# Layer one of a two-layer kernel: the transposes of the experts' units issued ahead of the next unit's first up projection

## The chip, the cores and the metric

One core of a Trainium2 chip runs the whole program. The metric is device time in microseconds (us) of one execution, as the median of three executions. A core has five engines that each work through a queue of their own in order and meet only at semaphores: TensorE (PE in the profile), VectorE (DVE), ScalarE (ACT), GpSimd (POOL) and SyncE (SP, which issues the DMAs).

## The reference, cut to what matters

Eight sequences of 256 tokens with 256 features pass through two layers. Layer zero is a linear attention with a gate; the change doesn't touch it. In layer one each sequence is normalised, goes through causal attention with 16 heads of 16, and beside it through a mixture of nine experts (eight routed, two chosen per token, and one shared), whose output gates the attention's.

```python
    xn = _layernorm(x, axis=-1)
    s = _L1_attn_ref(xn, ...)          # softmax(q k^T) v, 16 heads, then Wo
    g = _silu(_L1_ffn_ref(xn, ...))    # per expert: silu(rin @ w1.T) * (rin @ w3.T), then @ w2.T
    x = x + s * g
```

## The kernel before

Layer one goes sequence by sequence. The program of every engine is written by hand as `prologue`, then `body(0)`, a hardware loop over `body(1)` to `body(6)`, `body(7)` and a tail. A body has 16 slots `n`, one per attention head, and the order inside a slot is the order of the calls in `body`. What an engine does is fixed by that order and by the waits at the head of each call.

The experts' hidden layer is cut into 6 units `u` (2 blocks of 128 tokens, times 3 groups of 3 experts, so 384 columns). Unit `u` has the slots `2u` and `2u+1`. What happens to it, with the lines of the profile:

- TensorE, slot `2u`: `up(u, 0)`, six matmuls of 384 columns into bank 7 (L1711 to L1713).
- ScalarE, slot `2u`: `tanhs(u)` on bank 7 (L1638).
- VectorE, slot `2u`: `hidden_tanh(u)` writes `tu` (L1449).
- TensorE, slot `2u+1`: `up(u, 1)`, six matmuls into bank 6. It waits for `h_copied` of unit `u-1`, which is when bank 6 is free again.
- VectorE, slot `2u+1`: `hidden(u)`, three products into `hh` (L1457), which read bank 6 and raise `h_done`.
- TensorE, slot `2u+2`: `turn_hidden(u)`, three transposes of `hh` into bank 6 (L1836). It waits for `h_done`.
- ScalarE and VectorE, slot `2u+2`: `copy_hidden(u)` (L1645), and then `low_hidden(u)` (L1465), which raises `h_copied`.

Beside it runs the attention. Each slot has on TensorE a `turn(n)`, three transposes of one head's probabilities (L1784). Even slots also have `scores(n+2)` for two heads (L1774), and every fourth slot from 6 on a `product` (L1801) for four heads. VectorE has `head_max` (L1423, L1425) in every slot, and in even slots `copy_turn(n)` (L1431), which takes `turn(n)` out of bank 4. ScalarE has `exps` (L1620, L1622) in every slot and `copy_turn` in odd ones (L1628).

VectorE's order in an even slot `n = 2u` is: `head_max(n+2)`, `low_hidden(u-1)`, `copy_turn(n)`, then what belongs to other sequences or to the sums, and last `hidden_tanh(u)`. Those other steps are `layer0_branch` (L1366) in slot 2, `finish` (L1479, L1485) in slot 4, `moments` (L1375 to L1381) in slot 6, `centre` (L1387) in slot 8 and `invert_sums` (L1439) in slot 10. In an odd slot it is `head_max(n+2)`, `hidden(u)`. ScalarE's order in an even slot is `copy_hidden(u-1)`, `exps(n+2)`, `tanhs(u)`. Slot 12 brings the next sequence's `high_x` and `low_x` (L1601, L1392) and its projections. The branch, the moments, the centring and these projections are missing in `body(7)`, and `finish` is missing in `body(0)`.

Of the kernel before, what the change touches and what calls it, by code (L numbers as in the profile page):

```python
# [52 lines left out]
UNITS = BT * (EX // EG)  # L53
# [3 lines left out]
def wait(eng, sem, value):  # L57

    if isinstance(value, int) and value <= 0:
        return  # L60
    eng.wait_ge(sem, value)
# [976 lines left out]
def score_bank(n):  # L1038


    return 1 + (1 if n == SLOTS - 1 else n % 3)


def score_bank_before(n):

    return {0: -4, 1: -1, 2: -2, SLOTS - 1: SLOTS - 3}.get(n, n - 3)


def layer_one(nc, bank, x, xn, acc, g16, ident, identb, ones, wqkv, wqkv_in, wo_d, bq_d, bk_d, bv_d, bo_d,
# [659 lines left out]
    def _(pe):  # L1709
# [12 lines left out]
        def turn_x(b):  # L1722
            wait(pe, xn_done, BT * b)

            wait(pe, s1_done, b - 1)
            for m in range(BT):
                for c in range(CH):
                    last = pe.transpose(bank[0][:, c * SEQ + m * P:c * SEQ + (m + 1) * P],
                                        xn[:, m, c * P:(c + 1) * P], ident[:])
            last.then_inc(xT_done, 1)  # L1730
# [30 lines left out]
        def scores(b, n):  # L1761


            if n % HH == 0:
                pe.wait_ge(q_done, 2 * b + n // HH + 1)
                pe.wait_ge(k_done, 2 * b + n // HH + 1)
            for m in (n, n + 1):
                wait(pe, max_done, SLOTS * b + score_bank_before(m) + 1)
            for to, keys, tokens, first in ((slice(0, 2 * P), slice(0, SEQ), slice(P, SEQ), True),
                                            (slice(2 * P, 3 * P), slice(0, P), slice(0, P), False)):  # L1770
                for m in (n, n + 1):
                    h = ORDER[m]
                    c, r = h // HH, slice(32 * (h % HH // 2), 32 * (h % HH // 2) + 32)
                    part = pe.matmul(bank[score_bank(m)][:, to], qm[r, h % 2, c, tokens], kT[r, c, keys],  # L1774
                                     start=first, stop=not first)
                    if not first:
                        part.then_inc(scored, 1)

        def turn(b, n):
            pe.wait_ge(exp_done, SLOTS * b + n + 1)  # L1780
            wait(pe, turn_copied, SLOTS * b + n)

            for to, block in ((0, 2), (1, 0), (2, 1)):
                last = pe.transpose(bank[4][:, to * P:(to + 1) * P], prob[:, n % 4, block * P:(block + 1) * P],  # L1784
                                    ident[:])
            last.then_inc(turned, 1)

        def product(b, n):

            pe.wait_ge(turn_copied, SLOTS * b + n + 4)  # L1790
            if n == 0:
                pe.wait_ge(v_read, 2 * b + 2)

                wait(pe, oS_done, b)
            if n == HH:
                pe.wait_ge(v_late_done, b + 1)
            for key in range(2):
                for i in range(4):
                    h = ORDER[n + i]
                    c, r = h // HH, slice(32 * (h % HH // 2), 32 * (h % HH // 2) + 32)  # L1800
                    last = pe.matmul(bank[5][r, c * SEQ + key * P:(c + 1) * SEQ], vm[:, key, h // 2, h % 2, :],  # L1801
                                     probT[:, (n + i) % RING, 2 * key * P:(2 + key) * P],
                                     start=(h % 2 == 0 and key == 0), stop=(h % 2 == 1 and key == 1))
            if n == SLOTS - 4:
                last.then_inc(pv_done, 1)

        def up(b, u, i):
            t, g = unit(u)
            if i == 0:

                if u:
                    pe.wait_ge(tu_done, UNITS * b + u)
                else:
                    pe.wait_ge(q_done, 2 * b + 2)
                    pe.wait_ge(k_done, 2 * b + 2)
            else:

                if u:
                    pe.wait_ge(h_copied, UNITS * b + u)
                else:  # L1820
                    pe.wait_ge(v_read, 2 * b + 2)
                    pe.wait_ge(en_done, 2 * b + 2)
                    wait(pe, gy_done, b)
            if isinstance(b, int) and b == 0 and u < EX // EG:

                pe.wait_ge(w13_split, u + 1)
            for c in range(CH):
                s = slice(t * P, (t + 1) * P)
                last = three(bank[7 - i][:, 0:GE], xh[:, c, s], xl[:, c, s],
                             w13_hi[:, g, c, i, :], w13_lo[:, g, c, i, :], c == 0, c == CH - 1)  # L1830
            last.then_inc(w3_done if i else w1_done, 1)

        def turn_hidden(b, u):
            pe.wait_ge(h_done, UNITS * b + u + 1)
            for e in range(EG):
                last = pe.transpose(bank[6][:, e * P:(e + 1) * P], hh[:, e * P:(e + 1) * P], ident[:])  # L1836
            last.then_inc(h_turned, 1)

        def experts_sum(b, t, last):
            pe.wait_ge(h_copied, UNITS * b + UNITS)  # L1840
            if isinstance(b, int) and b == 0:
                pe.wait_ge(w2_split, 1)
            if t == 0 and not last:

                pe.wait_ge(v_read, 2 * b + 4)
                pe.wait_ge(en_done, 2 * b + 4)
            for e in range(EX):
                last = three(bank[6][:, t * HID:(t + 1) * HID], hT_hi[:, t, e, :], hT_lo[:, t, e, :],
                             w2_hi[:, e, :], w2_lo[:, e, :], e == 0, e == EX - 1)
            if t == BT - 1:  # L1850
                last.then_inc(y_done, 1)

        def turn_sums(b):
            pe.wait_ge(rsum_done, 2 * b + 2)
            if isinstance(b, int) and b == BATCHES - 1:

                pe.wait_ge(s1_done, b)
            else:
                pe.wait_ge(v_read, 2 * b + 3)
                pe.wait_ge(en_done, 2 * b + 3)  # L1860
            for m in range(BT):
                for c in range(CH):
                    last = pe.transpose(bank[0][:, c * SEQ + m * P:c * SEQ + (m + 1) * P],
                                        rsum[:, m, c * HH:(c + 1) * HH, :].rearrange("p h d -> p (h d)"), ident[:])
            last.then_inc(rsum_turned, 1)

        def project_out(b):
            if isinstance(b, int) and b == 0:
                pe.wait_ge(w2_in, 48)
            pe.wait_ge(oT_done, b + 1)  # L1870
            for t in range(BT):
                for c in range(CH):
                    last = pe.matmul(bank[0][:, t * HID:(t + 1) * HID], oT[:, c, t * P:(t + 1) * P], wo[:, c, :],  # L1873
                                     start=(c == 0), stop=(c == CH - 1))
            last.then_inc(wo_done, 1)
# [15 lines left out]
        def body(b, first=False, last=False):  # L1891
            for n in range(SLOTS):
                if n % 2 == 0:
                    if n + 2 < SLOTS:
                        scores(b, n + 2)
                    elif not last:
                        scores(b + 1, n + 2 - SLOTS)
                if n % 2 == 0 and n // 2 < UNITS:
                    up(b, n // 2, 0)
                if n % 2 == 0 and 1 <= n // 2 <= UNITS:  # L1900
                    turn_hidden(b, n // 2 - 1)
                if n % 4 == 2 and n >= 6:
                    product(b, n - 6)
                if n % 2 == 1 and n // 2 < UNITS:
                    up(b, n // 2, 1)
                turn(b, n)
                if n == 11 and not last:
                    turn_x(b + 1)
                if n == 0 and not first:
                    turn_sums(b - 1)  # L1910
                if n == 1 and not first:
                    project_out(b - 1)
                if n in (14, 15):
                    experts_sum(b, n - 14, last)
                if not last:
                    if n == 12:
                        project_qk(b + 1, 0)
                        project_v(b + 1, 0)
                    if n == 13:
                        project_v(b + 1, 1)  # L1920
                        project_qk(b + 1, 1)
            product(b, SLOTS - 4)

        def tail(b):
            turn_sums(b)
            project_out(b)

        program(pe, prologue, body, tail)
    ctx.close()

# [53 lines left out]
```

## Time and profile before

| | us |
|---|---|
| median of 3 executions | 1123.49 |
| lowest and highest | 1123.39 and 1124.07 |
| the profiled execution | 1120.47 |
| its span | 1118.8 |
| TensorE busy | 1057.5 (95% of the span) |
| VectorE busy | 731.7 (65%) |
| ScalarE busy | 590.1 (53%) |
| POOL busy | 315.3 (28%) |

Layer one starts near 690 us of the span. Its body takes some 50.6 us for each of the six sequences in the loop. In the timeline an engine's idle time stands in brackets behind the instruction that ended it, with what released it.

### The profile page before, as it was taken

The page shows a single profiled execution, that of the slowest core. Times are in us where ns is not written, and L with a number is a line of the kernel's source. Part 1 is how long each engine was busy: PE and PEld are TensorE (multiplying, and loading weights), DVE is VectorE, ACT ScalarE, POOL GpSimd, SP SyncE. Part 2 cuts the span into 40 slices and gives each one's busy share as a digit, 9 for nine tenths or more (in the row PEclk, how much of TensorE's full clock was granted, in tenths as well). Part 3 has the DMA queues.
Part 4 walks back from the last instruction along what each step waited for, and adds up shares of the span by engine and source line. Part 5 has one row for each costly group of instructions (what it writes and reads, how often), then busy time and mean ns, then how long its engine had stood idle before and what let it go on. Part 6 is the DMA issues. An engine that isn't in the chain of part 4 may idle for free. (4 is left out here: it accounts for less than half of the span.)

```text
span 1118.8 us, 24795 instructions
## 1 busy us (share of the span) xinstructions
PE 1057.5 (95%) x8372; PEld 896.6 (80%) x8373; DVE 731.7 (65%) x2397; ACT 590.1 (53%) x1427; POOL 315.3 (28%) x321
## 2 busy tenths in 40 slices
PE   5999999999999999999999997789999999999996
PEld 4888888888888888888888886677778787878875
DVE  6866666656656656656657556776676767676763
ACT  7555545545445545545455443555555646565563
POOL 6323324324314324323333324421011101011000
PEclk9999999999999999999999999899999999999999
DMA  6001001001001001001000002100000000000000
GB/s 208 2 1 42 8 1 47 0 0 47 0 0 47 0 0 47 0 0 47 0 0 1 1 1 98 50 1 10 2 9 0 9 0 9 0 9 9 0 11 10
DMA packets 10445, 20.46 MB, mean 18 GB/s; under 512 B 1312, under 2 KB 7328, under 8 KB 10400
## 3 DMA queue, kind: packets, MB, share of 16 engines
q1 hardware_dynamic: 10400, 19.88, 5.1%
q8 instruction: 26, 0.43, 0.2%
q14 instruction: 19, 0.16, 0.0%
HBM read 17.78 MB, written 2.10 MB: 18 GB/s over the span
## 5 line engine op out<-in xcount | busy, mean ns | idle before, releaser
L458 POOL TENSOR_TENSOR gated_lo<-gated,gated_hi 128x512 fp32r<-128x512 f32 x64 | 82.9, 1295 | 357.6 <-ACT gated_hi L562 357.6
L837 PE MATMUL bank<-xn_hi,w_hi 128*128 128x512 f32 x380 | 155.8, 410 | 0.9 <-ACT q L517 0.9
L837 PE MATMUL bank<-xn_lo,w_hi 128*128 128x512 f32 x380 | 149.2, 393 | 0.0
L837 PE MATMUL bank<-xn_hi,w_lo 128*128 128x512 f32 x380 | 148.3, 390 | 0.0
L643 DVE SCALAR_TENSOR_TENSOR gated<-th,bank 128x512 f32<-128x512 f32 x64 | 44.0, 687 | 128.0 <-ACT sq L567 123.6
L1620 ACT ACTIVATE prob<-prob,nmax 128x256 f32<-128x256 f32 x128 | 64.8, 506 | 117.1 <-DVE nmax L1425 116.4
L653 DVE TENSOR_TENSOR acc<-bank,acc 128x512 f32<-128x512 f32 x128 | 88.1, 689 | 42.1 <-PE bank L973 42.1
L623 DVE TENSOR_TENSOR aw<-bank,decay 128x256 f32<-128x256 f32 x256 | 106.4, 416 | 0.0
L926 PE MATMUL bank<-aw,v 128*64 128x256 f32 (+1 forms) x1024 | 97.3, 332 | 0.0
L630 DVE TENSOR_TENSOR q_lo<-q,q_hi 128x512 fp32r<-128x512 f32 x64 | 52.3, 817 | 64.8 <-ACT q_hi L521 64.7
L1711 PE MATMUL bank<-w_hi,xh 128*128 128x384 f32 x192 | 75.1, 391 | 19.9 <-DVE hT_lo L1465 19.2
L926 PEld LDWEIGHTS bank<-aw,v 128*64 128x64 f32 x1024 | 63.4, 136 | 26.9 <-issue 0.2
L837 PEld LDWEIGHTS bank<-xn_hi,w_hi 128*128 128x128 f32 x380 | 71.2, 187 | 16.9 <-ACT q L517 1.7
L837 PEld LDWEIGHTS bank<-xn_hi,w_lo 128*128 128x128 f32 x380 | 71.4, 188 | 15.9
L466 POOL TENSOR_TENSOR ssq<-ssq,sq 128x512 f32<-128x512 f32 x64 | 83.4, 1303 | 0.0
L543 ACT ACTIVATE v<-bank 128x512 f32<-128x512 f32 x64 | 38.2, 597 | 81.2 <-PE bank L889 81.2
L837 PEld LDWEIGHTS bank<-xn_lo,w_hi 128*128 128x128 f32 x380 | 71.4, 188 | 10.2
L973 PE MATMUL bank<-wo_hi,gated_hi 128*128 128x256 f32 x256 | 72.9, 285 | 2.3 <-POOL gated_lo L458 1.8
L907 PE MATMUL bank<-q_hi,k_hi 64*128 64x256 f32 (+1 forms) x512 | 74.6, 287 | 0.0
L889 PE MATMUL bank<-w_hi,xn_hi 128*128 128x256 f32 x256 | 73.6, 288 | 0.0
L517 ACT ACTIVATE q<-bank 128x512 f32<-128x512 f32 x64 | 38.4, 600 | 66.9 <-PE bank L837 64.4
L889 PE MATMUL bank<-w_lo,xn_hi 128*128 128x256 f32 x256 | 72.4, 283 | 0.0
(228 smaller groups left out, 3002.2 us busy)
## 6 DMA issues: line engine op xcount, KB each, us to landing
w_stage<-in_w SPq DMA_DIRECT2D x16, 640.5 KB, 4.6
w<-in_w SPq DMA_DIRECT2D x3, 768.0 KB, 6.5
x<-in_x SPq DMA_DIRECT2D x4, 512.0 KB, 5.8
out<-xo SPq DMA_DIRECT2D x8, 256.0 KB, 2.1
w<-in_w SPq DMA_DIRECT2D x1, 1152.0 KB, 10.1
wqkv<-in_wqkv SPq DMA_DIRECT2D x1, 776.0 KB, 9.7
w_out<-in_wo SPq DMA_DIRECT2D x1, 256.0 KB, 9.9
w_sc<-in_ffn_sc SPq DMA_DIRECT2D x1, 128.0 KB, 8.6
```

What stands on the lines that cost most here:

```text
L458: pool.tensor_tensor(gated_lo[:, s % 2, :], gated[:], gated_hi[:, s % 2, :].bitcast(F32), ALU.subtract).then_inc(gated_split, 1)
L466: pool.tensor_tensor(ssq[:, g * GROUP:(g + 1) * GROUP], ssq[:, g * GROUP:(g + 1) * GROUP], sq[:], ALU.add).then_inc(ssq_added, 1)
L623: dve.tensor_tensor(aw[:, j, 0:2 * P], bank[SCORE[j]][:, 0:2 * P], decay[:, head, :], ALU.mult)
L630: dve.tensor_tensor(q_lo[:], q[:], q_hi[:].bitcast(F32), ALU.subtract).then_inc(q_low, 1)
L653: dve.tensor_tensor(part, out[:], part, ALU.add).then_inc(acc_done, 1)
L837: last = pe.matmul(out, a[:, i, c, cols], b[:, c, toks], start=(c == 0 and a is w_hi and b is xn_hi), stop=(c == CH - 1 and a is w_lo))
L889: last = pe.matmul(bank[1 - i][:, m * 2 * P:(m + 1) * 2 * P], a[:, c, toks], b[:, :, c, 2 * P:3 * P], start=(c == 0 and a is xn_hi and b i ...
L907: part = pe.matmul(bank[SCORE[2 * b + h]][:, o:o + n], a[rows(h), keys:keys + P], m[rows(h), queries], start=(a is k_hi and m is q_hi), st ...
L926: last = pe.matmul(out, v[:, s // 2 % 2, 2 * b + tile, s % 2, r], cols, start=(tile == 0), stop=(tile == 1))
L973: last = pe.matmul(out[:, m * HID:(m + 1) * HID], a[:, s % 2, toks], b[i][:], start=(a is gated_hi and b is wo_hi), stop=(a is gated_lo))
L1620: act.activation(prob[:, n % 4, 0:2 * P], s[:, 0:2 * P], ACT.Exp, bias=nmax[:, n, 1:2], scale=-1.0, accum_out=sums[:, 1, h:h + 1])
L1711: pe.matmul(out, a_hi, b_hi, start=first, stop=False)
```

## The change

In even slots `turn_hidden` of the unit before is called ahead of `up` of this unit, and so ahead of its waits and of its six matmuls. Nothing is added or removed, and the programs of the other four engines stay as they are.

```diff
@@ -1895,10 +1895,10 @@
                         scores(b, n + 2)
                     elif not last:
                         scores(b + 1, n + 2 - SLOTS)
+                if n % 2 == 0 and 1 <= n // 2 <= UNITS:
+                    turn_hidden(b, n // 2 - 1)
                 if n % 2 == 0 and n // 2 < UNITS:
                     up(b, n // 2, 0)
-                if n % 2 == 0 and 1 <= n // 2 <= UNITS:
-                    turn_hidden(b, n // 2 - 1)
                 if n % 4 == 2 and n >= 6:
                     product(b, n - 6)
                 if n % 2 == 1 and n // 2 < UNITS:
```

TensorE's queue in slot 4 of the loop's body, before: from the last scores to the first matmul of slot 5. `w13` are the up weights and `xh`, `xl` the two parts of the normalised input.

```order
L1774 MATMUL bank2<-kT,qm 128x128
L1812 REGISTER_ALU
L1711 MATMUL bank7<-w13_hi,xh 128x384
L1712 MATMUL bank7<-w13_lo,xh 128x384
L1713 MATMUL bank7<-w13_hi,xl 128x384
L1711 MATMUL bank7<-w13_hi,xh 128x384
L1712 MATMUL bank7<-w13_lo,xh 128x384
L1713 MATMUL bank7<-w13_hi,xl 128x384
L1836 MATMUL bank6<-ident,hh 128x128 x3
L1784 MATMUL bank4<-ident,prob 128x128 x3
L1711 MATMUL bank6<-w13_hi,xh 128x384
```

The same place in the changed kernel:

```order
L1774 MATMUL bank2<-kT,qm 128x128
L1834 REGISTER_ALU
L1836 MATMUL bank6<-ident,hh 128x128 x3
L1711 MATMUL bank7<-w13_hi,xh 128x384
L1712 MATMUL bank7<-w13_lo,xh 128x384
L1713 MATMUL bank7<-w13_hi,xl 128x384
L1711 MATMUL bank7<-w13_hi,xh 128x384
L1712 MATMUL bank7<-w13_lo,xh 128x384
L1713 MATMUL bank7<-w13_hi,xl 128x384
L1784 MATMUL bank4<-ident,prob 128x128 x3
L1711 MATMUL bank6<-w13_hi,xh 128x384
```

The three transposes of `hh` moved ahead of six matmuls into bank 7, so that these six now stand behind the wait for `hh`. The transposes of `prob` stay where they were.

TensorE's queue in slot 6 of the loop's body, before, where a product (`probT`, `vm`) comes in:

```order
L1713 MATMUL bank7<-w13_hi,xl 128x384
L1836 MATMUL bank6<-ident,hh 128x128 x3
L1801 MATMUL bank5<-probT,vm 32x256 x4
L1801 MATMUL bank5<-probT,vm 32x128 x4
L1784 MATMUL bank4<-ident,prob 128x128 x3
```

And in the changed kernel:

```order
L1834 REGISTER_ALU
L1836 MATMUL bank6<-ident,hh 128x128 x3
L1711 MATMUL bank7<-w13_hi,xh 128x384
L1712 MATMUL bank7<-w13_lo,xh 128x384
L1713 MATMUL bank7<-w13_hi,xl 128x384
L1711 MATMUL bank7<-w13_hi,xh 128x384
L1712 MATMUL bank7<-w13_lo,xh 128x384
L1713 MATMUL bank7<-w13_hi,xl 128x384
L1801 MATMUL bank5<-probT,vm 32x256 x4
L1801 MATMUL bank5<-probT,vm 32x128 x4
L1784 MATMUL bank4<-ident,prob 128x128 x3
```

Between the transposes of `hh` and those of `prob` stood the product alone; now the six matmuls stand there too.

## Rows read from the trace of the kernel before

**Rows 1.** The page's costliest groups: busy, mean ns, idle before and its releaser

```profile
L1711 PE MATMUL bank<-w_hi,xh 128*128 128x384 f32 x192 | 75.1, 391 | 19.9 <-DVE hT_lo L1465 19.2
```

**Rows 2.** Windows: length, busy PE, PEld, DVE, ACT, POOL, clock, DMA, GB/s

```profile
713.00:715.00 2.00, 2.00 (x10) 1.81 (x7) 2.00 (x14) 1.27 (x5) 0.00 (x0) 0.50 0.00 0
...
811.27:861.89 50.62, 47.37 (x375) 39.82 (x372) 35.94 (x167) 28.42 (x104) 6.58 (x13) 1.00 0.01 5
```

**Rows 3.** Timeline (start, duration, engine, what), `turn(1)` of `body(0)`

```profile
711.38 0.52 PE L1784 MATMUL bank<-ident,prob 128*128 128x128 f32 x3 [4.49 <-DVE probT L1431]
```

**Rows 4.** Timeline, slots 2 and 3 of the body in rows 2

```profile
816.44 0.92 PE L1774 MATMUL bank<-kT,qm 32*128 32x256 f32 x8
...
817.29 0.45 PE L1711 MATMUL bank<-w_hi,xh 128*128 128x384 f32 x1
...
818.45 0.49 PE L1836 MATMUL bank<-ident,hh 128*128 128x128 f32 x3
818.77 0.49 PE L1784 MATMUL bank<-ident,prob 128*128 128x128 f32 x3
...
818.97 0.49 ACT L1645 ACTIVATE hT_hi<-bank 128x384 fp32r<-128x384 f32 x1 [2.40 <-PE bank L1836]
...
819.49 0.56 DVE L1465 TENSOR_TENSOR hT_lo<-bank,hT_hi 128x384 fp32r<-128x384 f32 x1 [1.45 <-ACT hT_hi L1645]
...
819.97 0.55 DVE L1431 COPY probT<-bank 128x384 f32<-128x384 f32 x1
...
821.22 0.55 DVE L1449 SCALAR_TENSOR_TENSOR tu<-th,bank 128x384 f32<-128x384 f32 x1
...
822.25 0.86 DVE L1457 SCALAR_TENSOR_TENSOR hh<-tu,half_s,bank 128x128 f32<-128x128 f32 x3
```

**Rows 5.** Timeline, slots 4 and 5

```profile
825.22 0.55 DVE L1431 COPY probT<-bank 128x384 f32<-128x384 f32 x1
...
825.36 0.44 PE L1711 MATMUL bank<-w_hi,xh 128*128 128x384 f32 x1 [0.84 <-DVE hT_lo L1465]
...
827.17 0.55 DVE L1449 SCALAR_TENSOR_TENSOR tu<-th,bank 128x384 f32<-128x384 f32 x1
...
828.19 0.86 DVE L1457 SCALAR_TENSOR_TENSOR hh<-tu,half_s,bank 128x128 f32<-128x128 f32 x3
```

**Rows 6.** Timeline, slots 6 and 7

```profile
829.11 0.55 PE L1836 MATMUL bank<-ident,hh 128*128 128x128 f32 x3
...
829.59 0.86 PE L1801 MATMUL bank<-probT,vm 128*32 128x256 f32 x16
...
830.38 0.55 PE L1784 MATMUL bank<-ident,prob 128*128 128x128 f32 x3
...
830.96 0.87 ACT L1638 ACTIVATE th<-bank,half_s 128x128 f32<-128x128 f32 x3
830.96 0.56 DVE L1431 COPY probT<-bank 128x384 f32<-128x384 f32 x1 [0.18 <-PE bank L1784]
...
832.62 0.56 DVE L1449 SCALAR_TENSOR_TENSOR tu<-th,bank 128x384 f32<-128x384 f32 x1
...
833.66 0.86 DVE L1457 SCALAR_TENSOR_TENSOR hh<-tu,half_s,bank 128x128 f32<-128x128 f32 x3
```

**Rows 7.** Timeline, slots 8 and 9

```profile
836.16 0.55 DVE L1431 COPY probT<-bank 128x384 f32<-128x384 f32 x1
...
838.36 0.86 DVE L1457 SCALAR_TENSOR_TENSOR hh<-tu,half_s,bank 128x128 f32<-128x128 f32 x3
```

**Rows 8.** Timeline, slots 10 to 12

```profile
841.67 0.56 DVE L1431 COPY probT<-bank 128x384 f32<-128x384 f32 x1 [0.19 <-PE bank L1784]
...
842.57 0.56 DVE L1449 SCALAR_TENSOR_TENSOR tu<-th,bank 128x384 f32<-128x384 f32 x1 [0.18 <-ACT th L1638]
...
843.60 0.86 DVE L1457 SCALAR_TENSOR_TENSOR hh<-tu,half_s,bank 128x128 f32<-128x128 f32 x3
...
846.42 0.38 PE L1711 MATMUL bank<-xh,wqkv_hi 128*128 128x256 f32 x1 [0.68 <-DVE xl L1392]
```

## The prediction, written before the changed kernel ran

> **What bounds the kernel now.** I read the page's costliest groups first, for the idle time in front of TensorE, which is 95% busy. The largest wait in layer one stands before the up projections: 19.2 us for `hT_lo` [rows 1], the copy that frees bank 6. Then the busy times of one loop body [rows 2]: 50.62 us long, TensorE busy 47.37, its clock at 1.00, that is 2.4 GHz. So 3.25 us per body is all that any new order on TensorE could win, some 26 us over eight bodies. Then the timeline of that body, slot by slot, for what is late where. The reader is to follow one moment, which I call H(u): three products of `hidden(u)` are done and its transposes may start. In slot 6 these transposes did wait: `hh` began at 828.19 and took 0.86 [rows 5], the transposes began at 829.11 [rows 6], so H lies 0.92 behind the start of `hh`. That puts H(1) to H(5) before at 823.17, 829.11, 834.58, 839.28 and 844.52 [rows 4 to 8].
>
> **What the change does.** It adds no instruction. In each of five slots per body (2 to 10; slot 12 has no up projection) the transposes of `hh` no longer have six matmuls ahead of them, and the six matmuls have the wait for H ahead of them. Two things follow, with opposite signs.
>
> The gain: after the transposes go ScalarE's and VectorE's copies, and then bank 6 is free. Transposes to ScalarE's copy is 0.52, that to VectorE's copy 0.52 [rows 4]. With the matmuls behind the transposes instead of ahead, these copies run under 1.16 us of matmuls (817.29 to 818.45) and the 0.84 us waits [rows 5] go.
>
> The loss: `turn(n)` now comes a whole up projection later as seen from H. VectorE's `copy_turn(n)` waits for it, VectorE's `tu` is queued behind that copy and behind the step between them, the next `hh` behind `tu`, and the next H closes the circle. Before, the six matmuls stood ahead of the transposes, beside VectorE's `hidden`, and were no part of this circle. I now walk it.
>
> Terms. Scores take 0.85 to the next group, the six matmuls 1.16, the transposes 0.32 in a running queue [rows 4]. After a wait the transposes took 0.48 to the product [rows 6], of which a part is the gap before any product, so I take 0.38 to the matmuls after a wait. Matmuls to product I take 1.26, as that gap of 0.10 stays there. Product to `turn` is 0.79; `turn` to VectorE's copy is 0.58 behind a product [rows 6], and 0.52 elsewhere, like the transposes in rows 4. From `tu` to `hh` is 1.02 to 1.04, and 0.92 more is H.
>
> Slot 2. `hidden(0)` is long done, so the transposes run at 817.29 at once, and `turn(2)` is again at 818.77, since the order inside is all that changed. `copy_turn(2)` can start at 819.29 and no longer waits behind `low_hidden` (819.49 to 819.97 [rows 4]). From the copy to `tu` is 1.25, from there to `hh` 1.03. H(1) is 819.29 + 1.25 + 1.03 + 0.92 = 822.49, or 0.68 earlier than before.
>
> Slot 4. H(1) to H(2): 0.38 + 1.16 + 0.52 to the copy, 1.95 from the copy to `tu`, 1.02, 0.92 [rows 5], together 5.95. Before it was 5.94. No change, and the 0.68 is kept.
>
> Slot 6. 0.38 + 1.26 + 0.79 + 0.58 to the copy, 1.66 with the moments to `tu`, 1.04, 0.92 [rows 6], together 6.63. Before it was 5.47. The copy came 1.85 behind H and now comes 3.01 behind it: a loss of 1.16.
>
> Slot 8. 0.38 + 1.16 + 0.52 to the copy, 2.20 from there to `hh` with the centring between, 0.92 [rows 7], together 5.18. Before it was 4.70: a loss of 0.48.
>
> Slot 10. 0.38 + 1.26 + 0.79 + 0.58, then 0.90 less the 0.18 of waiting for `th`, 1.03, 0.92 [rows 8], together 5.68. Before it was 5.24: a loss of 0.44.
>
> ScalarE does not bind here. Its `tanhs` began 1.85 behind H in slot 6 and took 0.87 [rows 6], so `tu` could start some 2.76 behind H, and by the terms above it starts at 3.23 or later. Nor does TensorE: scores plus two up projections, two `turn`s and the transposes are some 4.4 us, with a product some 5.2, below every H to H above. The waits for `hT_lo` vanish, since `low_hidden` now ends some 1.6 behind H and its matmuls come at 1.96 or later. What stands in their place is a wait of TensorE at the transposes, about 0.9 in slot 4, 1.6 in slot 6, 1.3 in slot 8 and 0.8 in slot 10.
>
> Sum for a loop body: -0.68 + 0.01 + 1.16 + 0.48 + 0.44 = +1.41. The start of slot 12 keeps it: the wait at 846.42 for `xl` [rows 8] hangs on ScalarE's work behind the same `head_max` that stands just ahead of `hh`, so it moves by 1.41 as well, and nothing behind it waits for anything else. Six loop bodies give 8.5. `body(7)` has no branch, no moments and no centring between copy and `tu`, so in slots 2 and 8 `th` binds instead and the circle is as short as the queue; by the same terms I get -0.5 there. `body(0)` has no `finish` in slot 4 and gains there some, but has the rest: I take +0.4. The sum is +8.4. Against the profiled execution that is 1120.47 + 8.4 = 1128.9; that execution lies 3.02 below the median, so I put 1123.49 + 8.4 = 1131.9 against the median.
>
> The least certain term is the start after a wait. With 0.32 instead of 0.38 and no extra gaps a body costs some 0.9; with 0.48 throughout and the same again at the matmuls behind it, some 1.8. Over six bodies, with half a us to either side for each of the two others, that is 1128 to 1136.
>
> **The rivals.**
>
> Faster. The wait for bank 6 goes and nothing takes its place. This needs H(u) before the scores of slot 2u+2 are through, in every slot. Rows 6 speak against it, where the transposes waited even with six matmuls ahead of them. If it were so, the whole 19.2 us [rows 1] would be won: 1104. If the turn of slot 6 were early by some other cause, a body would fall by some 0.7, the gain of slot 2, in all 5: 1118. The Trainium skill (Perfetto Trace Analysis, section Optimization Strategy) says to find the gaps on the most contended engine and to let what they wait for start sooner. By that rule alone this change is right and the time 1104. I give the case 7 in 100, as the trace shows that the wait's releaser is itself in a circle with the step put behind it.
>
> No change. The loss is made and absorbed in slot 12, where TensorE waits 0.68 for `xl` and where the scores are ready late. It decides if ScalarE's work for `xl` hangs on something that is not moved. Then a body keeps at most some 0.3: 1123 to 1126. 9 in 100.
>
> Slower by the clock. TensorE's new waits are up to 1.6 us each, and four to a body. After one of 4.49 us early in layer one [rows 3] the clock stood at 0.50, that is 1.2 GHz, for 2 us [rows 2], and nowhere else in the loop. Should one stall in each body bring that back, the scores and six matmuls of about 2.0 us there would take twice as long, some 2 us per body more, in all 8 + 16: up to 1148, or 1140 with half of it. The Trainium skill (TensorE: Matmul & The Clock Gate, section A second HAM failure mode) describes a kernel whose short idle times between groups of matmuls let the clock swing. By that rule the time is 1140 to 1148. The body with waits of 0.84 shows 1.00, so the trace gives it little: 7 in 100.
>
> **How the numbers follow.** The forecast has 77 in 100, and its own range is 1128 to 1136. The range of 8 in 10 has to take in a part of the case without change, so it reaches down to 1124 and up to 1136. A measurement of this kernel tells 0.2% from no change, 2.3 us. Slower: 0.77 + 0.07 = 0.84. Within it: 0.09. Faster: 0.07.
>
> **What the profile of the changed kernel would show.** The wait of L1711 for `hT_lo` in the loop bodies gone; L1836 waiting for `hh` in slots 4, 6, 8 and 10, some 4.6 us in a body; the loop body at 52.0 instead of 50.6 with TensorE's busy time unchanged; VectorE's `copy_turn` in slot 6 some 3.0 behind the start of the transposes where it was 1.85; `body(7)` no longer than before; clock 1.00. If the waits at L1836 sum to less than 3 us in a body, the walk is wrong, most likely in the H of slot 6. If H(2) to H(3) is not near 6.6, the circle through `copy_turn` is not what binds.

## The result, and the profile after

| | before | changed |
|---|---|---|
| median of 6 executions, us | 1123.14 | 1129.67 |
| lowest and highest | 1120.67 and 1124.07 | 1127.98 and 1131.91 |
| the profiled execution | 1120.47 | 1131.01 |
| its span | 1118.8 | 1129.3 |
| mean clock of TensorE in it | 0.997 | 0.988 |

The changed kernel is slower: ratio 1.0062, 95% interval 1.0047 to 1.0078, or 6.5 us. The two profiled executions lie 10.5 us apart, since that of before is among its quickest and that of the changed kernel among its slower ones. The mean clock says the same: 19 executions of the kernel before, timed with later runs, have 0.989 to 0.997 and mostly 0.992, so the 0.997 of its trace is as high as any. A comparison of the two traces has to say how much of it is chance.

The page's costliest groups answer [rows 1] with this row of the changed kernel:

```profile
L1711 PE MATMUL bank<-w_hi,xh 128*128 128x384 f32 x192 | 75.7, 394 | 0.7 <-DVE hT_lo L1465 0.7
```

The wait for `hT_lo` fell from 19.2 to 0.7 us. TensorE's waits over the whole trace show what took its place (released by, us in total, times, longest):

```profile
PE bank L1836 <- DVE hh L1457: 36.0, 33, 2.1
```

One loop body of the changed kernel by window, in the columns of [rows 2], and TensorE's waits in it:

```profile
872.68:924.05 51.37, 45.79 (x374) 39.59 (x373) 36.01 (x167) 28.43 (x104) 6.57 (x12) 1.00 0.01 5
```

```profile
PE bank L1836 <- DVE hh L1457: 4.8, 4, 1.6
PE bank L1711 <- DVE xl L1392: 0.7, 1, 0.7
```

In the body before, from slot 2 at 816.44 to 867.07, the waits at bank 6 were these, beside the same 0.7 at `xl`:

```profile
PE bank L1711 <- DVE hT_lo L1465: 2.2, 3, 0.8
```

The body is 51.37 us long where it was 50.62, at full clock, with four waits at the transposes of `hh`, 4.8 us, in place of three at bank 6. From slot 2 to slot 2 the six bodies before are 50.61 on average and the four undisturbed ones of this trace 51.36 to 51.41, so an undisturbed loop body costs 0.77 more. TensorE is busy for 45.79 in it where it was 47.37, with as many matmuls to within one; the prediction had this unchanged, and no run here shows why it fell. The timeline of that body has H in it, which I read as in the prediction from the start of `hh` or of its transposes (slots 2 to 12, to set beside [rows 4 to 8]):

```profile
872.68 0.92 PE L1774 MATMUL bank<-kT,qm 32*128 32x256 f32 x8
...
875.49 0.56 DVE L1431 COPY probT<-bank 128x384 f32<-128x384 f32 x1 [0.29 <-PE bank L1784]
...
878.70 0.55 PE L1836 MATMUL bank<-ident,hh 128*128 128x128 f32 x3 [0.95 <-DVE hh L1457]
...
884.56 0.55 PE L1836 MATMUL bank<-ident,hh 128*128 128x128 f32 x3 [1.65 <-DVE hh L1457]
...
884.87 0.42 PE L1711 MATMUL bank<-w_hi,xh 128*128 128x384 f32 x1
...
886.10 0.86 PE L1801 MATMUL bank<-probT,vm 128*32 128x256 f32 x16
...
886.89 0.55 PE L1784 MATMUL bank<-ident,prob 128*128 128x128 f32 x3
...
887.47 0.56 DVE L1431 COPY probT<-bank 128x384 f32<-128x384 f32 x1 [1.24 <-PE bank L1784]
...
889.13 0.56 DVE L1449 SCALAR_TENSOR_TENSOR tu<-th,bank 128x384 f32<-128x384 f32 x1
...
891.08 0.55 PE L1836 MATMUL bank<-ident,hh 128*128 128x128 f32 x3 [1.41 <-DVE hh L1457]
...
896.11 0.55 PE L1836 MATMUL bank<-ident,hh 128*128 128x128 f32 x3 [0.81 <-DVE hh L1457]
...
900.61 0.86 DVE L1457 SCALAR_TENSOR_TENSOR hh<-tu,half_s,bank 128x128 f32<-128x128 f32 x3
...
903.43 0.38 PE L1711 MATMUL bank<-xh,wqkv_hi 128*128 128x256 f32 x1 [0.68 <-DVE xl L1392]
```

VectorE's copy in slot 6, at 887.47, waited 1.24 us for `turn(6)`; before it waited 0.18 [rows 6]. It comes 2.91 behind the transposes of `hh` at 884.56, where it was 1.85. H goes through 878.71, 884.57, 891.08, 896.11 and 901.53.

| us | before | walk | measured |
|---|---|---|---|
| scores of slot 2 to H(1) | 6.73 | 6.05 | 6.03 |
| H(1) to H(2) | 5.94 | 5.95 | 5.86 |
| H(2) to H(3) | 5.47 | 6.63 | 6.51 |
| H(3) to H(4) | 4.70 | 5.18 | 5.03 |
| H(4) to H(5) | 5.24 | 5.68 | 5.42 |
| all five | 28.08 | 29.49 | 28.85 |

What the loop bodies don't explain is the clock. In this trace body(1) is 52.92 us long and body(6) 52.63. This is slot 6 of body(1), with the transposes of `hh` behind a wait of 1.64 us, and the window around it:

```profile
780.27 0.78 PE L1836 MATMUL bank<-ident,hh 128*128 128x128 f32 x3 [1.64 <-DVE hh L1457]
780.70 0.67 PE L1711 MATMUL bank<-w_hi,xh 128*128 128x384 f32 x1
781.16 0.52 PE L1712 MATMUL bank<-w_lo,xh 128*128 128x384 f32 x1
...
782.90 1.30 PE L1801 MATMUL bank<-probT,vm 128*32 128x256 f32 x16
```

```profile
780.00:785.00 5.00, 4.73 (x31) 3.64 (x32) 1.62 (x8) 3.08 (x12) 1.19 (x1) 0.66 0.15 52
```

The granted clock is 0.66 on the mean of these 5 us, a mixture of full and half, 2.4 and 1.2 GHz: some 3.4 us of them at half. The six matmuls take 2.20 to the product (780.70 to 782.90), where 884.87 to 886.10 is 1.23. These matmuls are now part of the circle, so the fall lengthens it: 8.05 from these transposes to the next ones instead of 6.51.

The 10.5 us between the two traces are then: the order in six loop bodies, 4.6; the falls in body(1) and body(6), 1.5 + 1.3; from slot 2 of body(0) to slot 2 of body(1), 54.01 before and 56.52 now, 2.5, with the clock at 0.5 to 0.6 from 710 to 720 us, where it was 0.83, and a second fall behind a wait of 2.14 us at the transposes of 739.00 (0.66 from 739 to 744); from slot 2 of body(7) to the end, 49.29 before and 49.85 now, 0.6, with a fall in it.

### The profile page after: what moved, and what is told of

Read it like the earlier page. It is cut to its first block and busy times, and to the rows that moved or that the text cites. A ratio compares the mean times of both kernels' runs of the same rounds, so it can differ in the third digit from the quotient of the medians.

```text
span 1129.3 us, 24795 instructions
## 1 busy us (share of the span) xinstructions
PE 1053.7 (93%) x8372; PEld 899.8 (80%) x8373; DVE 731.8 (65%) x2397; ACT 590.6 (52%) x1427; POOL 315.0 (28%) x321
```

## The experiments

All runs use the inputs, the outputs and the arithmetic of the kernels above; the orders below are those of TensorE's `body` alone. Each was timed in rounds against the kernel before on the same chip.

**Turn first.** The changed kernel, with `turn` of even slots called right behind `turn_hidden`, ahead of the up projection.

```diff
                 if n % 2 == 0 and 1 <= n // 2 <= UNITS:
                     turn_hidden(b, n // 2 - 1)
+                if n % 2 == 0:
+                    turn(b, n)
                 if n % 2 == 0 and n // 2 < UNITS:
                     up(b, n // 2, 0)
...
-                turn(b, n)
+                if n % 2 == 1:
+                    turn(b, n)
```

> Even slots run scores, turn_hidden, turn, up, product: the transposes of hh stay ahead of the up projection as in the changed kernel, and the transposes of prob go ahead of it too. Theory (the loss is that turn(n), and with it VectorE's copy_turn and tu, stands a whole up projection behind H): the copy of slot 6 comes some 1.5 us behind the transposes of hh instead of 2.9, H(2) to H(3) falls from 6.5 to 5.3 to 5.5, the loop body is some 50.1 (50.6 before, 51.4 changed), and the time 1118 to 1121 against 1123 before. Rival (the loss is the up projection itself that comes later, by way of tanh and the next hh): no better than the changed kernel, 1128 to 1131.

Measured: 1117.45 against 1122.18, ratio 0.9953 (0.9941 to 0.9966). All loop bodies are 49.40 long. The timeline of slot 6, with the transposes of `hh`, those of `prob`, VectorE's copy, and the next `hh`:

```profile
877.96 0.55 PE L1836 MATMUL bank<-ident,hh 128*128 128x128 f32 x3 [0.96 <-DVE hh L1457]
...
878.67 0.52 PE L1784 MATMUL bank<-ident,prob 128*128 128x128 f32 x3 [0.16 <-ACT probT L1628]
...
879.54 0.55 DVE L1431 COPY probT<-bank 128x384 f32<-128x384 f32 x1
...
882.38 0.86 DVE L1457 SCALAR_TENSOR_TENSOR hh<-tu,half_s,bank 128x128 f32<-128x128 f32 x3
```

The copy comes 1.58 behind the transposes, and H(3) at 883.30 is 5.33 behind H(2), as the theory has it and not the rival. The body came out 0.7 shorter than I expected. Against the changed kernel's it is 1.97 shorter: 1.18 of that lies between H(2) and H(3), 0.38 between H(1) and H(2) (5.48 for 5.86), 0.34 ahead of H(1) (5.69 behind the scores of slot 2 instead of 6.03), and 0.09 behind H(4).

**Turn before product.** The changed kernel, with `product` called behind `turn` instead of ahead.

```diff
-                if n % 4 == 2 and n >= 6:
-                    product(b, n - 6)
                 if n % 2 == 1 and n // 2 < UNITS:
                     up(b, n // 2, 1)
                 turn(b, n)
+                if n % 4 == 2 and n >= 6:
+                    product(b, n - 6)
```

> The changed kernel with the product of slots 6, 10 and 14 put behind the transposes of prob instead of ahead; the transposes of hh and the up projections stay as in the changed kernel. Theory (the circle goes through VectorE's copy of turn(n), which the product holds up by 0.79): H(2) to H(3) 5.7 to 5.9 instead of 6.5, H(4) to H(5) 4.8 to 5.3 instead of 5.5, loop body some 50.0 to 50.4, time 1119 to 1124. Rival (the circle goes through tanh and the second up projection): loop body 51.4, time 1127 to 1131.

Measured: 1122.65 against 1123.15, ratio 1.0004 (0.9993 to 1.0015). Slot 6 of an undisturbed body, with both groups of transposes, the copy and the next transposes of `hh`:

```profile
1030.96 0.55 PE L1836 MATMUL bank<-ident,hh 128*128 128x128 f32 x3 [1.64 <-DVE hh L1457]
...
1032.39 0.49 PE L1784 MATMUL bank<-ident,prob 128*128 128x128 f32 x3
...
1032.92 0.56 DVE L1431 COPY probT<-bank 128x384 f32<-128x384 f32 x1 [0.30 <-PE bank L1784]
...
1036.53 0.55 PE L1836 MATMUL bank<-ident,hh 128*128 128x128 f32 x3 [0.44 <-DVE hh L1457]
```

The copy is 1.96 behind instead of 2.91, and the next transposes 5.57 behind instead of 6.51: of 0.95 taken from the copy's delay all 0.94 come back in the circle. Two bodies were undisturbed, at 49.95 and 49.90, a little below the 50.0 to 50.4 expected. In the other four the clock fell and they took 50.92 to 51.03. From H(4) to H(5) I expected 4.8 to 5.3. The transposes of slot 12 come 5.51 behind those of slot 10, as in the changed kernel, but in slot 12 they wait for TensorE's queue and not for H. The products into `hh` show H itself:

```profile
1040.63 0.86 DVE L1457 SCALAR_TENSOR_TENSOR hh<-tu,half_s,bank 128x128 f32<-128x128 f32 x3
...
1045.62 0.86 DVE L1457 SCALAR_TENSOR_TENSOR hh<-tu,half_s,bank 128x128 f32<-128x128 f32 x3 [0.20 <-PE bank L1713]
```

H(4) to H(5) is 4.99 for 5.42, so slot 10 gave 0.43, and the two slots with a product make up 1.37 of the 1.45 by which the undisturbed body is shorter.

**One slot at a time.** The edit is the same four times, with another list of slots; the others keep the order before.

```diff
+                ahead = n in (2,)
+                if ahead:
+                    turn_hidden(b, n // 2 - 1)
                 if n % 2 == 0 and n // 2 < UNITS:
                     up(b, n // 2, 0)
-                if n % 2 == 0 and 1 <= n // 2 <= UNITS:
+                if n % 2 == 0 and 1 <= n // 2 <= UNITS and not ahead:
                     turn_hidden(b, n // 2 - 1)
```

Slot 2 alone:

> Only slot 2 has the transposes of hh ahead of the up projection; slots 4 to 12 are as before. Theory (slot 2 is where the change gains, since its hh is long done, and slots 6 to 10 lose): every body is 0.7 us shorter, loop body 49.9, the wait of the up projection in slot 3 gone, time 1117 to 1119. Rival (the gain of slot 2 is swallowed by the next wait whatever the order there): loop body 50.6, time 1122 to 1124.

Slots 2 and 4:

> Slots 2 and 4 have the transposes of hh ahead of the up projection, the others are as before. Theory (slot 4 costs nothing by itself): loop body 49.5 as with slot 2 alone, time 1113 to 1116. Rival (slot 4 costs too, hidden in the changed kernel under what slot 6 adds): loop body 49.8 to 50.1, time 1116 to 1119.

Slot 6 alone:

> Only slot 6 is changed, where a product stands between the two groups of transposes. Theory: this slot alone costs 1.0 us a body, loop body 51.6, with a wait for hh of 1.3 us in slot 6, time 1130 to 1133, with the clock falling in some bodies as in the changed kernel. Rival (the loss is spread evenly or comes from the end of the body): loop body 50.6 to 50.9, time 1123 to 1125.

Slots 8 and 10:

> Only slots 8 and 10 have the transposes of hh ahead of the up projection. Theory (each of the two costs what the walk gave, 0.48 and 0.44, or what the changed kernel's trace shows, 0.3 and 0.2): loop body 51.1 to 51.5, time 1126 to 1130. Rival (these slots cost only because slot 6 made everything late): loop body 50.6, time 1122 to 1124.

One undisturbed loop body of each by window (columns as in [rows 2]), in this order: slot 2, slots 2 and 4, slot 6, slots 8 and 10.

```profile
918.04:967.56 49.52, 47.31 (x374) 39.76 (x373) 36.00 (x167) 28.41 (x104) 6.58 (x12) 1.00 0.02 5
```

```profile
865.69:915.52 49.83, 47.05 (x373) 39.75 (x373) 36.11 (x167) 28.40 (x104) 6.59 (x12) 1.00 0.01 5
```

```profile
869.97:921.61 51.64, 47.05 (x374) 39.76 (x373) 35.92 (x167) 28.43 (x104) 6.58 (x12) 1.00 0.01 5
```

```profile
870.18:921.29 51.11, 46.62 (x374) 39.74 (x373) 35.81 (x167) 28.39 (x104) 6.59 (x12) 1.00 0.01 5
```

| moved | loop body, us | against 50.61 | time, us | ratio, interval |
|---|---|---|---|---|
| slot 2 | 49.52 | -1.10 | 1114.85 | 0.9933, 0.9920 to 0.9945 |
| slots 2, 4 | 49.82 | -0.79 | 1115.92 | 0.9939, 0.9925 to 0.9953 |
| slot 6 | 51.64 | +1.03 | 1129.88 | 1.0071, 1.0058 to 1.0084 |
| slots 8, 10 | 51.11 | +0.50 | 1125.81 | 1.0033, 1.0020 to 1.0045 |

The bodies are means of the undisturbed ones; the differences are taken before rounding. The parts add up: -1.10 + 0.31 + 1.03 + 0.50 = +0.74, and the whole change is +0.77. Slot 6 costs 1.0 alone, as expected, and needs nothing from the other slots. TensorE's wait in front of its transposes is 1.26 us,

```profile
882.63 0.55 PE L1836 MATMUL bank<-ident,hh 128*128 128x128 f32 x3 [1.26 <-DVE hh L1457]
```

and the next transposes start at 889.14, 6.51 later as in the changed kernel. Slots 8 and 10 cost by themselves, at the lower end of what I expected, so that rival falls. Slot 2 gave more than 0.7, and the time came out below the 1117 to 1119 expected; slot 4 is not free but costs 0.31 beside it, and there the rival was right on the body. These are the `hh` of slots 3 and 5 in the two runs, slot 2 alone and then slots 2 and 4:

```profile
923.15 0.86 DVE L1457 SCALAR_TENSOR_TENSOR hh<-tu,half_s,bank 128x128 f32<-128x128 f32 x3
...
928.71 0.86 DVE L1457 SCALAR_TENSOR_TENSOR hh<-tu,half_s,bank 128x128 f32<-128x128 f32 x3
```

```profile
870.79 0.86 DVE L1457 SCALAR_TENSOR_TENSOR hh<-tu,half_s,bank 128x128 f32<-128x128 f32 x3
...
876.65 0.86 DVE L1457 SCALAR_TENSOR_TENSOR hh<-tu,half_s,bank 128x128 f32<-128x128 f32 x3
```

H(1) lies 6.03 behind the scores of slot 2 in slot 2 alone, 0.70 less than before, as walked. The rest of its gain is H(1) to H(2), 5.56 for 5.94. Before, the transposes of slot 4 started 0.53 behind H(1), since TensorE's queue was late; now, with the wait of slot 3 gone, they start 0.14 behind it. With slot 4 moved too the interval is 5.86, and that is the 0.31.

In the trace of slot 2 alone one of six bodies had a fall of the clock and took 50.91, with 0.70 from 845 to 850 us; the mean in the table leaves it out. In the run of slot 6 I had expected falls as in the changed kernel. None of the loop bodies in its trace had one, though its wait is 1.26 us long, and none in that of slots 8 and 10, with waits of 1.24 and 0.80.

**Filling the waits.** The changed kernel, with matmuls on a constant into bank 0 ahead of `turn_hidden`; their result is never read. First in slot 6 alone, with five of them, then in slots 6, 8 and 10, of which this is the diff.

```diff
+                if n in (6, 8, 10):
+                    if n == 6:
+                        wait(pe, s1_done, b)
+                    for _ in range({6: 6, 8: 5, 10: 3}[n]):
+                        pe.matmul(bank[0][:].rearrange("p (i n) -> p i n", i=4), identb[:],
+                                  identb[:].rearrange("p (o n) -> p o n", o=1).to_broadcast([P, 4, P]),
+                                  start=True, stop=True)
                 if n % 2 == 0 and 1 <= n // 2 <= UNITS:
                     turn_hidden(b, n // 2 - 1)
```

> The changed kernel with five matmuls of 512 columns on constants, whose result nobody reads, put between the scores and the transposes of hh in slot 6, where TensorE waited 1.65 us. Theory (what the undisturbed loop body of the changed kernel, +0.77 us, doesn't explain of the +6.5 us is the clock, which fell to 1.2 GHz behind that wait in some bodies): no fall of the clock in the loop, mean clock 0.995 or more, all loop bodies 51.4, time 1126.5 to 1128.5. Rival (the wait has nothing to do with the clock's fall): falls as before, mean clock 0.988, time 1129 to 1132.

> The changed kernel once more, beside the next run. Loop bodies of 51.4 where the clock stays up, and some of 52.6 to 52.9 where it falls behind the wait in slot 6; mean clock 0.985 to 0.992, time 1128 to 1132.

> The changed kernel with matmuls on constants ahead of the transposes of hh in slots 6, 8 and 10 (six, five and three of 512 columns), which nearly fill TensorE's waits there. Theory (these waits let the clock fall): no fall in the loop and in the last body, mean clock above that of the changed kernel in the same call by 0.003 or more, time 1124.5 to 1127.5. Rival (the falls come from elsewhere, from the 4.5 us wait in body(0) and from chance): mean clock the same as the changed kernel's, time 1127 to 1131.

| | time, us | ratio, interval | mean clock of the timed executions | loop bodies in the trace with a fall |
|---|---|---|---|---|
| changed, first trace | 1129.67 | 1.0062, 1.0047 to 1.0078 | 0.985 to 0.992 | 2 of 6 |
| changed, once more | 1129.03 | 1.0054, 1.0040 to 1.0068 | 0.986 to 0.990 | 3 of 6 |
| slot 6 filled | 1127.08 | 1.0049, 1.0035 to 1.0062 | 0.986 to 0.993 | 0 of 6 |
| slots 6, 8, 10 filled | 1126.97 | 1.0032, 1.0022 to 1.0042 | 0.990 to 0.997 | 0 of 6 |

Only "once more" and the last row were timed side by side. They differ by 2.1 us, with a mean clock of 0.989 over 5 executions and 0.993 over 9. This is a loop body of the last row, and TensorE's waits in it:

```profile
869.14:920.54 51.40, 49.16 (x388) 40.72 (x387) 35.99 (x167) 28.40 (x104) 6.58 (x12) 1.00 0.01 5
```

```profile
PE bank L1836 <- DVE hh L1457: 1.4, 3, 0.9
PE bank L1711 <- DVE xl L1392: 0.7, 1, 0.7
```

It is as long as the undisturbed body of the changed kernel, so the fill cost nothing there and the order alone makes 51.4. In all traces of the unfilled kernel 5 of 12 loop bodies had a fall, at 1.2 to 1.6 us each; with fill none of 12. That the matmuls on the constant kept the clock up is what this suggests. In timed executions it is less clear: with slot 6 alone filled I had expected a mean clock of 0.995 or more, none had it, the clocks overlap those of the changed kernel, and two of its executions took over 1128. The fall early in body(0) stayed in every one of these traces, while the one at 739 us is in both traces without fill and in neither with it. For the last body I had expected no fall with slots 6, 8 and 10 filled, and that failed:

```profile
1105.00:1110.00 5.00, 5.00 (x40) 3.95 (x39) 0.86 (x4) 1.36 (x5) 0.76 (x2) 0.66 0.01 3
```

There the fill is not free either: from slot 2 of body(7) to the end it takes 49.88, where the unfilled second trace takes 48.22, and the transposes of slot 8, at 1092.16, stand 6.12 behind those of slot 6 instead of 5.33, as the five matmuls ahead of them start only at 1091.07 and run for 1.25 us, past H.

**What gives a faster kernel.** Two more orders, both with slot 2 moved. The first has `turn` of slots 0 and 2 ahead of the up projection too (a part of its diff; the later call of `turn` is left for the other slots alone):

```diff
+                if n in (0, 2):
+                    turn(b, n)
                 if n % 2 == 0 and n // 2 < UNITS:
                     up(b, n // 2, 0)
```

> Slot 0 has the transposes of prob ahead of the up projection, slot 2 both groups of transposes ahead of it; all other slots are as before. From the starts of the transposes of hh in the first experiments: with turn first, the stretch over the body's end was 22.9 us and that from slot 2 to slot 4 was 4.84, against 23.3 and 5.31 with slot 2 alone moved; the order before had 20.9 from slot 4 to slot 12 against 21.7 with turn first everywhere. Theory (each slot's cost is its own, so the best of both add up): loop body 48.6, time 1107 to 1111. Rival (what is won early in a body is lost at slot 4, since VectorE's queue from slot 4 on can't follow): loop body 49.3 to 49.5, time 1112 to 1117.

Measured: 1113.67 against 1123.15, ratio 0.9918 (0.9903 to 0.9934), loop body 49.48. The rival was right on the body: the order in slot 0, and that of `turn(2)`, give nothing on top of slot 2 alone, whose body is 49.52. My sum had put together intervals from two orders as if each were a slot's own. It is still the fastest kernel of the study, though its interval overlaps that of slot 2 alone. The first traces I added up did not show it: the intervals run between transposes, not between H.

The other has slot 2 as in the run with slot 2 alone, and `product` behind `turn` as in the diff of the second experiment.

> Slot 2 alone has the transposes of hh ahead of the up projection, and in slots 6, 10 and 14 the product stands behind the transposes of prob. Theory (in the order before, too, VectorE's copy of turn(6) waits for the product, 0.18 us by the trace, and what follows it is on the way to the next H): loop body 49.1 to 49.3, time 1110 to 1114. Rival (the product has cover enough in the order before): loop body 49.5, time 1113 to 1116.

Measured: 1119.83 against 1122.76, ratio 0.9968 (0.9956 to 0.9979), loop body 49.71. Both the theory and the rival missed: with the order before in slots 4 to 12 the product behind `turn` costs 0.2 a body. By the starts of `hh` the theory was right on its own interval, H(2) to H(3) being 5.18 for 5.46 with slot 2 alone; but H(3) to H(4) is 5.00 for 4.70, since the transposes of slot 8 now start 0.36 behind H(3), and 0.19 more goes behind H(5), which I have not traced.

## Why the prediction was right, and where it was not

The time was forecast at 1131.9 and measured at 1129.67; 8.4 us of loss against 6.5. That is nearer than the parts were.

- The main step held. The circle runs through `turn(n)`, VectorE's copy, `tu`, `hh` and H, and the six matmuls were put into it. Turn first and turn before product took them, or the product, out of the copy's way, and the loss in slot 6 went (5.33 and 5.57 for 5.47 before, where the changed kernel has 6.51); the run of slot 6 alone brought it back whole, 1.03 for a term of 1.16. The rival "faster" fell with the wait for `hT_lo`: it went, 19.2 to 0.7, and 36.0 at `hh` came.
- The terms were too large by 0.64 in a body, 1.41 against 0.77, through all five intervals of the table. The largest fault is the start after a wait, taken at 0.38: in slot 6 it was 0.31 (884.56 to 884.87), as short as in a running queue. Four times 0.07 is 0.28. The six matmuls to the product took 1.23 for 1.26, in two slots. Most of the rest is VectorE: in slot 8 it went from the copy to `hh` in 2.14 instead of 2.20, and in slot 10 from the copy at 899.00 to `hh` at 900.61 in 1.61 instead of 1.75. The lower end that I had set for the term, 0.9 a body, was still above the measured 0.77.
- "Slot 4: no change" was right for the interval between H(1) and H(2), 5.86 for 5.94, but not as the price of moving slot 4. Beside slot 2 alone it costs 0.31 and slot 2 alone gains 1.10, because the interval before held 0.53 of lateness of TensorE's own queue that slot 2 takes away. The walk took both together at -0.67, and both together measured -0.79.
- The rival of the clock came true in part, and the forecast had nothing for it. It had 7 in 100 and a price of 8 to 16 us more. What came was a fall in 5 of 12 loop bodies at 1.2 to 1.6 each, some 3.5 us over six bodies, where the rival had 2 us in every body, against none in the trace of before. The sentence that failed is that the body with waits of 0.84 shows 1.00, so that the trace gives the clock little: the new waits are up to 1.65 and there are four. The Trainium skill (TensorE: Matmul & The Clock Gate, section A second HAM failure mode) describes a kernel in which short idle times between groups of matmuls let the clock swing between its two levels. These traces agree that the clock falls and comes back, with 0.66 over 5 us in the window above; that the waits bring the falls they only suggest, by the fill.
- Of the signs, the waits at L1836 came, 4.8 for 4.6. TensorE's busy time unchanged and a clock of 1.00 throughout did not. The cover of the up projection in odd slots was given as 1.96 against 1.6 behind H; its own terms make it 1.86, and the trace has 1.72 (878.70 to 880.42) against 1.67, so the waits for `hT_lo` went by 0.05 only.
- body(7) was forecast at -0.5. Without a fall, from its slot 2 to the end is 48.22 in the second trace of the changed kernel against 49.29, so -1.1. body(0) was forecast at +0.4 and came 2.5 longer in the first trace; there the clock was at half for longer and fell a second time, so the order's own share in it stays open.
- The range of no change, that slot 12 absorbs the loss, fell: the projection behind `xl` starts 30.75 behind the scores of slot 2 at 872.68, where it was 29.98, 0.77 later, and its wait is 0.68 as before.

So the nearness of the sum is in part luck: a loop term too large by 3.8 us over six bodies stood against falls of the clock and a body(0) that were put too low. Between the two traces that gives 10.5 for 8.4. Between the medians, 6.5, it can only be estimated, since the one trace of before has a better clock than its usual 0.992. The changed kernel has 0.989, so about 0.003 of 1123 us twice, 6.7 us, more at half; at 1.2 to 1.6 for 3.4 us, as in its loop bodies, that costs 2.4 to 3.1. With 4.6 for the order and -1.1 for body(7) the estimate is 5.9 to 6.6, body(0)'s order left out.

## What to carry to other kernels

A wait that is long because its releaser stands in a circle is not shortened by moving its releaser's work forward, if what is pushed back stands in the same circle. Before moving a group in an in-order queue, write the circle down with both orders and price every group that changes sides, slot by slot: here the same edit won 1.1 us in one slot, where the input was ready long before, and lost 1.0 in another, and only the first is worth keeping.

## What the runs showed of the hardware

Transposes after a wait of 1.65 us handed on to the next matmuls in 0.31 us, the same as in a queue that ran; I had expected 0.06 more. And waits of up to 1.65 us, in a body in which TensorE is busy for 45.79 of 51.37 us, sometimes let the granted clock drop to half for some us and sometimes not: 5 of 12 bodies of the changed kernel had a fall, 7 did not, with the same waits. With turn before product, whose longest wait is 1.64, 4 of 6 had one; with slot 6 alone moved, a wait of 1.26 us, none of six; and with slot 2 alone moved, where no wait in a loop body is above 0.7 us, one of six. So a long wait is neither needed nor enough for it. Matmuls on a constant in those waits, which cost no time in the undisturbed loop body, left no fall in twelve loop bodies; one came all the same in the last body.
